# A decoder layer on one core: the second attention laid out in 12 slots per batch

## The edit

The maxima of a batch are 12 units in place of 21 products. For each block of 500 keys, three units are pairs of products of 64 rows, one on partitions 0 to 63 (heads 0 to 7) and one on partitions 64 to 127 (heads 8 to 15), into two neighbouring banks, which one reduction reads; the fourth unit is a single product of what is left over. Units run over the border of periods (`unit`). The weights `xk` and `xv` are multiplied by a centring matrix, so that the context is only scaled: its mean and shift are no longer subtracted. The scale comes from four small VectorE operations on the statistics and one power on GpSimd; VectorE applies it, in three pieces of four chunks. Of the rotation, ScalarE copies the keys with their offset to SBUF, VectorE shuffles the copy, and GpSimd multiplies and adds; ScalarE rounds the high part, which GpSimd made before. Keys, values and turned context share one bank. The context is padded to 128 partitions and loaded in three pieces per batch; the queries' DRAM copy has its axes in the order in which they are read, and the high part also stays in SBUF, where the maxima read it. The sums are stored once per two batches. Removed lines that stand in the kernel above are mostly left out here.

```diff
+def variance(dve, at, n, whole):
+    stats, d, v = at["stats"], at["apart"][:], at["square"][:]
+    done = VAR_STEPS * n
+    dve.wait_ge(at["stats_made"], NC * (n + 1))
+    dve.tensor_tensor(d, stats[:, :, 1], stats[:, :, 4], ALU.subtract).then_inc(at["var_made"], 1)
+    if whole:
+        positive(dve, at["rstd_made"], n)
+    dve.tensor_tensor(v, stats[:, :, 2], stats[:, :, 5], ALU.add).then_inc(at["var_made"], 1)
+    dve.wait_ge(at["var_made"], done + 2)
+    dve.scalar_tensor_tensor(out=d, in0=d, scalar=float(D // 4), in1=d, op0=ALU.mult, op1=ALU.mult)\
+       .then_inc(at["var_made"], 1)
+    dve.wait_ge(at["var_made"], done + 3)
+    dve.scalar_tensor_tensor(out=v, in0=v, scalar=float(D * EPS_LN), in1=d, op0=ALU.add, op1=ALU.add)\
+       .then_inc(at["var_made"], 1)
 def inverse_deviation(pool, at, n):
+    pool.wait_ge(at["var_made"], VAR_STEPS * (n + 1))
+    positive(pool, at["xn_made"], NB * n)
+    pool.tensor_tensor(at["rstd"][:], at["square"][:], at["power"][:], ALU.pow).then_inc(at["rstd_made"], 1)
+def normalise_context(dve, at, n, half, r):
+    if r == 0:
+        dve.wait_ge(at["rstd_made"], n + 1)
+    x = at["xin"][0:CH, half, PIECE * r:PIECE * (r + 1), :]
+    dve.tensor_tensor(x, x, strided(at["rstd"][:, PIECE * r:PIECE * (r + 1)], [[1, PIECE], [0, D]]), ALU.mult)\
+       .then_inc(at["xn_made"], 1)
...
-                if n == 21:
-                    act.wait_ge(start["rstd_made"], RSTD_STEPS)
-                    for c in range(NC):
-                        at = start["xin"][:, 0, c, :]
-                        act.activation(at, at, ACT.Identity, bias=start["shift"][:, c:c + 1],
-                                       scale=start["rstd"][:, c:c + 1]).then_inc(start["xn_made"], 1)
...
+        BV, BX, BK = 4, 5, 6
+        LAST_ROWS = NH // 2 * T % 128
+        NPAIR = NH // 2 * T // 128
+        UNIT_AT = 5
...
+        def unit(p, c):
+            return (p + 2, c - UNIT_AT) if c >= UNIT_AT else (p + 1, c + NU - UNIT_AT)
...
+            def next_context(i, n, r):
+                positive(sp, xT_made, NB * (seq(i, n) - 2) + r + 1)
+                piece = slice(PIECE * r, PIECE * (r + 1))
+                sp.dma_start(xin[:, n % 2, piece, :], ctx_in[seq(i, n), :, piece]).then_inc(ctx_got[n % 2], 16)
...
+                    if c in (2, 4, 6, 8) and live(i, p + 1):
+                        stack_keys(i, p + 1, c // 2 - 1)
+                    if c == 8 and live(i, p + 1):
+                        negated_maxima(i, p + 1)
+                    if c in (0, 3, 5) and live(i, p + 4) and (not isinstance(i, int) or p + 4 >= 2):
+                        next_context(i, p + 4, (0, 3, 5).index(c))
+                    if c == 7 and live(i, p + 2):
+                        next_queries(i, p + 2)
+                    if c == 1 and (p - 1) % 2 and live(i, p - 1):
+                        sums(i, p - 1)
...
             def keys(i, n, r):
+                if r == 0:
+                    pe.wait_ge(xT_out, NB * (seq(i, n) + 1))
                 if r == 1:
+                    positive(pe, v_out, NB * seq(i, n))
+                if r == 2:
                     positive(pe, m_made, seq(i, n))
+                if r:
+                    pe.wait_ge(k_out, NB * seq(i, n) + r)
+                pe.matmul(psum[:, BX, 0:KB], prep["xk"][:], xT[:, n % 2, r * KB:(r + 1) * KB],
                           start=True, stop=True).then_inc(k_made, 1)
...
+            def maxima(i, n, u):
+                r, m = divmod(u, NPAIR + 1)
+                cols = slice(r * KB, (r + 1) * KB)
                 if m == 0:
                     pe.wait_ge(k_hi, NB * seq(i, n) + r + 1)
+                if u == 0:
+                    pe.wait_ge(qm_made, seq(i, n) + 1)
+                if u == NPAIR:
+                    pe.wait_ge(ql_made, 2 * (seq(i, n) + 1))
+                positive(pe, g_red, NU * seq(i, n) + u)
+                if m < NPAIR:
+                    q = qmax[:, n % 2, :, :].rearrange("p h q -> p (h q)")
+                    for a in range(2):
+                        half, at = slice(64 * a, 64 * a + 64), 128 * m + LAST_ROWS * a
+                        mm = pe.matmul(psum[:, BK + a, 0:KB], q[half, at:at + 128], khi[half, n % 2, cols],
+                                       start=True, stop=True)
+                else:
+                    mm = pe.matmul(psum[:, BK, 0:KB], last[:, n % 2, :], khi[:, n % 2, cols], start=True, stop=True)
+                mm.then_inc(g_made, 1)
...
+                    if c in (0, 4, 8) and live(i, p + 2):
+                        keys(i, p + 2, c // 4)
+                    if 1 <= c <= 3 and live(i, p + 1):
+                        vals(i, p + 1, c - 1)
+                    if c >= 9 and live(i, p + 3):
+                        turn(i, p + 3, c - 9)
+                    n, u = unit(p, c)
+                    if live(i, n):
+                        maxima(i, n, u)
                     if c == 0 and live(i, p - 1):
                         values(i, p - 1, NC - 1)
                     if c > 0 and live(i, p):
                         values(i, p, c - 1)
+                    if c == 6 and live(i, p + 1):
                         pe.wait_ge(g_max, seq(i, p + 1) + 1)
...
+            def offset_keys(i, n, r):
+                act.wait_ge(k_rot, NB * seq(i, n) + r + 1)
+                positive(act, k_crossed, NB * seq(i, n) + r)
+                act.activation(kb[:], psum[:, BX, 0:KB], ACT.Identity, bias=prep["off"][:, 2:3]).then_inc(k_out, 1)
...
+            def round_keys(i, n, r):
+                act.wait_ge(k_sum, NB * seq(i, n) + r + 1)
+                if r == 0:
+                    positive(act, stack_got[n % 2], 16 * 3 * NG * pair(i, n))
+                    positive(act, g_made, NU * (seq(i, n) - 1))
+                act.copy(khi[:, n % 2, r * KB:(r + 1) * KB], kt[:, r, 0, :]).then_inc(k_hi, 1)
...
+            def last_queries(i, n):
+                act.wait_ge(qm_made, seq(i, n) + 1)
+                positive(act, g_made, NU * (seq(i, n) - 1))
+                q = qmax[:, n % 2, :, :].rearrange("p h q -> p (h q)")
+                for a, at in ((0, 128 * NPAIR), (1, 0)):
+                    half = slice(64 * a, 64 * a + 64)
+                    act.copy(last[half, n % 2, half], q[half, at:at + LAST_ROWS]).then_inc(ql_made, 1)
...
-                    n, step = (p + 3, c - 9) if c >= 9 else (p + 2, c + 3)
-                    if step < NC // 2 and later(i, n):
-                        act.wait_ge(rstd_made, RSTD_STEPS * (seq(i, n) + 1))
-                        for t in (2 * step, 2 * step + 1):
-                            at = xin[:, n % 2, t, :]
-                            act.activation(at, at, ACT.Identity, bias=shift[:, t:t + 1], scale=rstd[:, t:t + 1])\
-                               .then_inc(xn_made, 1)
...
+                    if c == 5 and live(i, p + 2):
+                        last_queries(i, p + 2)
+                    if c in (3, 7, 11) and live(i, p + 2):
+                        round_keys(i, p + 2, c // 4)
...
+            def reduce(i, n, u):
+                r, m = divmod(u, NPAIR + 1)
+                dve.wait_ge(g_made, NU * seq(i, n) + u + 1)
+                if u == 0:
+                    positive(dve, g_max, seq(i, n))
+                if m < NPAIR:
+                    dve.tensor_reduce(strided(mx[:], [[(NPAIR + 1) * NB, 2]], m * NB + r), psum[:, BK:BK + 2, 0:KB], AX.X,
+                                      ALU.max).then_inc(g_red, 1)
+                else:
+                    dve.tensor_reduce(mx[:, NPAIR, r:r + 1], psum[:, BK, 0:KB], AX.X, ALU.max).then_inc(g_red, 1)
+            def rotate(i, n, r):
+                t, rope = kt[:, r, :, :], tab[:, :, r * KB:(r + 1) * KB]
+                dve.wait_ge(k_made, NB * seq(i, n) + r + 1)
+                positive(dve, k_split, NB * (seq(i, n) - 1) + r + 1)
+                dve.scalar_tensor_tensor(out=t[:, 0, :], in0=psum[:, BX, 0:KB], scalar=prep["off"][:, 2:3],
+                                         in1=rope[:, 0, :], op0=ALU.add, op1=ALU.mult).then_inc(k_rot, 1)
+                dve.wait_ge(k_out, NB * seq(i, n) + r + 1)
+            def cross(r):
+                dve.stream_shuffle(mask=partner, out=kt[:, r, 1, :], in_=kb[:]).then_inc(k_crossed, 1)
...
+                for c in range(NC):
+                    n, u = unit(p, c)
+                    if c in (0, 4, 8) and live(i, p + 2):
+                        rotate(i, p + 2, c // 4)
+                    if live(i, n):
+                        reduce(i, n, u)
+                    if c in (0, 4, 8) and live(i, p + 2):
+                        cross(c // 4)
+                    if c == 4 and live(i, p + 1):
+                        dve.wait_ge(g_red, NU * (seq(i, p + 1) + 1))
+                        dve.tensor_reduce(mx1[:], mx[:], AX.X, ALU.max).then_inc(g_max, 1)
+                    if 1 <= c <= 3 and later(i, p + 3):
+                        statistics(i, p + 3, 6 + 2 * (c - 1))
+                    if c == 3 and later(i, p + 3):
```

(95 more changed lines are left out.)

323 lines of the change are left out of this document (100 added, 223 removed).

## The program it belongs to

```python
# x: (32, 56, 128), ctx: (32, 1500, 128); 16 heads of 8
q_in  = layernorm(x,   gamma, beta)
kv_in = layernorm(ctx, gamma, beta)
q = rope(heads(q_in  @ Wq.T))
k = rope(heads(kv_in @ Wk.T))
v =      heads(kv_in @ Wv.T)
scores = q @ k.T * 8 ** -0.5 + temporal_bias(56, 1500)
attended = softmax(scores) @ v
```

## Baseline

| | |
|---|---|
| time, median of 3 runs | 1248.46 us (1247.2 to 1257.05) |
| profiled execution: time, span | 1248.52 us, 1245.5 us |
| TensorE (PE), weight loads (PEld) busy | 1006.6 us (81%), 716.0 us (57%) |
| VectorE (DVE) busy | 917.3 us (74%) |
| ScalarE (ACT) busy | 702.0 us (56%) |
| GpSimd (POOL) busy | 798.8 us (64%) |
| granted TensorE clock, mean | 0.902 |
| DMA packets | 97930, 168.95 MB |

### Profiler output for the unedited kernel

One profiled execution on the slowest core, in us unless ns is written; L12 is line 12 of the kernel. 1 busy time (PEld: TensorE's weight loads), 2 busy tenths in 40 slices (PEclk: granted clock), 3 DMA queues, 4 the chain that ended last, 5 costly groups with the idle time before them and its releaser, 6 DMA issues. The chain is left out here.

```text
span 1245.5 us, 33600 instructions
## 1 busy us (share of the span) xinstructions
PE 1006.6 (81%) x11080; PEld 716.0 (57%) x11080; DVE 917.3 (74%) x2383; ACT 702.0 (56%) x1160; POOL 798.8 (64%) x974
## 2 busy tenths in 40 slices
PE   6884269999999999999999999999999996730660
PEld 4443136666666666666666666666666764730450
DVE  7353488989988989998999999899899870570015
ACT  5443036766666677666667776666776654220322
POOL 6432187888777888877888887788878750107150
PEclk9876578999999999999999999999999998855685
DMA  7100545666676666666766666776666553801114
GB/s 201 51 16 30 107 100 144 153 162 168 169 175 157 156 150 156 165 168 175 169 155 152 155 162 173 169 171 157 149 157 161 145 150 120 277 0 36 40 30 96
DMA packets 97930, 168.95 MB, mean 136 GB/s; under 512 B 50058, under 2 KB 69946, under 8 KB 97368
## 3 DMA queue, kind: packets, MB, share of 16 engines
q1 hardware_dynamic: 95640, 165.07, 53.3%
q0 software_dynamic: 1664, 2.31, 0.7%
q10 hardware_dynamic: 576, 0.92, 0.2%
HBM read 80.90 MB, written 13.95 MB: 76 GB/s over the span
## 5 line engine op out<-in xcount | busy, mean ns | idle before, releaser
L1131 DVE TENSOR_REDUCE b_mx<-psum 128x1 f32<-128x500 f32 x672 | 434.0, 668 | 64.2 <-PE psum L1038 63.6
L1085 ACT ACTIVATE b_prob<-psum 125x896 f32<-125x896 f32 x384 | 352.4, 918 | 90.0 <-PE psum L986 80.2
L1038 PE MATMUL psum<-b_khi,b_qmax 128*128 128x500 f32 x672 | 310.5, 468 | 26.9 <-POOL b_khi L1218 17.1
L986 PE MATMUL psum<-b_qstack,b_stack 123*125 123x224 f32 x1536 | 245.8, 282 | 46.1 <-DMA b_qstack<-bias_nodes 27.3
L986 PEld LDWEIGHTS psum<-b_qstack,b_stack 123*125 123x125 f32 x1536 | 216.4, 190 | 77.6 <-DMA b_qstack<-bias_nodes 34.7
L969 PE MATMUL psum<-b_prob,cross_vx 125*32 125x112 f32 x6144 | 227.7, 266 | 0.7 <-ACT b_prob L1085 0.5
L969 PEld LDWEIGHTS psum<-b_prob,cross_vx 125*32 125x32 f32 x6144 | 134.7, 109 | 132.2 <-issue 124.5
L1038 PEld LDWEIGHTS psum<-b_khi,b_qmax 128*128 128x128 f32 x672 | 128.4, 191 | 91.0 <-issue 56.1
L1096 ACT ACTIVATE xin<-xin,ctx_shift,ctx_rstd 125x128 f32<-125x128 f32 x372 | 161.6, 487 | 21.3 <-POOL ctx_shift L189 21.3
L1199 POOL TENSOR_TENSOR b_qstack<-b_qs,ct 96x896 fp32r<-96x896 f32 x96 | 158.6, 1678 | 0.0
L1222 POOL TENSOR_TENSOR b_klo<-b_k,b_khi 128x500 fp32r<-128x500 f32 x96 | 128.5, 1339 | 13.8
(11 more groups left out here) (208 smaller groups left out, 1085.5 us busy)
## 6 DMA issues: line engine op xcount, KB each, us to landing
b_stack<-b_khi SPq DMA_DIRECT2D x256, 187.5 KB, 3.4
b_qstack<-bias_nodes SPq DMA_DIRECT2D x384, 91.0 KB
b_stack<-b_klo SPq DMA_DIRECT2D x128, 187.5 KB, 3.6
xin<-ctx_in SPq DMA_DIRECT2D x32, 672.0 KB
c_w<-w SPq DMA_DIRECT2D x2, 2048.0 KB, 11.8
o_sums<-b_o SPq DMA_DIRECT2D x32, 112.0 KB, 2.4
c_o<-o_sums SPq DMA_DIRECT2D x4, 896.0 KB, 7.5
b_qs<-xq_split SPq DMA_DIRECT2D x96, 28.0 KB, 1.7
```

Of the source, the lines that this page charges most:

```text
L986: mm = pe.matmul(psum[0:CH, 2 * (c % 2) + g // 2, GC * (g % 2):GC * (g % 2 + 1)], stack[0:97 + 2 * HAT, n % 2, g, c * CH:(c + 1) * CH], qs ...
L1038: pe.matmul(psum[:, BK[j % 2], 0:KB], qmax[:, n % 2, :, :].rearrange("p h q -> p (h q)")[:, m * 128:(m + 1) * 128], khi[:, n % 2, r * KB:( ...
L1085: act.activation(prob[:, c % 3, :].rearrange("p (a c) -> p a c", a=2), psum[0:CH, 2 * (c % 2):2 * (c % 2) + 2, 0:HALF], ACT.Exp).then_inc( ...
L1131: dve.tensor_reduce(mx[:, j % NMX, j // NMX:j // NMX + 1], psum[:, BK[j % 2], 0:KB], AX.X, ALU.max).then_inc(g_red, 1)
```

## Timing with the edit

The kernel now needs 6.3% more time.

The changed kernel takes 1329.98 us (median, 1323.1 to 1331.25) against 1248.49 us before: 1.063 times the time, 95% interval 1.059 to 1.067. It is 81 us slower.

What follows compares the result with a forecast made beforehand. TensorE was taken as the first limit of the second attention, VectorE as the second. Batches of 26.5 us for 27.2 give 22 us over 32 batches, and 6 us go outside the loop: 1248.5 - 22 - 6 = 1220 us, range 1172 to 1258.

Steps and rivals of the forecast that it cites:

- about 3 us a batch go, and TensorE's work is near 23 us: TensorE, second attention: 21 maxima products of 0.46 us become 9 side-by-side pairs and 3 singles, about 3 us a batch less.
- I walk through the twelve slots to 26 to 27 us: Second attention's batch, VectorE and TensorE ending last by turns: say 26.5 us from 27.2, 22 us off over 32 batches.
- Both new waits: Unit's product waits for the last unit's reduction (one buffer); VectorE waits for ScalarE's key copy before reducing, three times a batch.
- The case given as the strongest against the forecast: Second attention: scaling collides with GpSimd each time and the single buffer costs a wait in every slot; 28 us a batch, 1268 us.
- The prices of VectorE's work: Per batch: double reductions about 1.15 us each, context's scaling 3.8 us on; VectorE relieved by under 3 us in all.
- Outside the loop: Before the second attention: 4.72 us of scaling leaves ScalarE, first maxima skip a late query load, small stores cost some; 6 us off.

## Looking back

### Why the prediction was wrong

**Forecast 1220 us, measured 1329.98 us.** Two causes of nearly equal size make the kernel slower than before: TensorE's clock falls in two of every four batches, and at full clock a batch of the new layout takes 28.8 us where one took 27.2. With useless products in TensorE's idle stretch the clock stays whole, and the loop over the batches falls from 937.7 to 898.9 us: 38.8 us are the clock and what it brings about. 39.6 us are left over the 859.3 us of the kernel before. In a full-clock batch TensorE is busy for 25.7 us and stands for 3.0, before for 25.9 and 1.3: the change took almost no work from TensorE and made it stand longer.

**The step that failed: "about 3 us a batch go, and TensorE's work is near 23 us".** That sum put two 64-row products side by side in place of two 128-row products of 0.46 us each. They do run side by side: a pair takes 0.49 us from its start to its end. The maxima's own busy time fell as forecast, from 9.6 us a batch (105.4 us in 11) to 6.5 with the clock whole (50.8 us of pairs and 24.1 us of singles in about 11.5 batches). But the records of neighbouring products overlap, and TensorE's busy time as a whole fell by 0.2 us a batch, not 3. With the wait for ScalarE's copy moved and the scaling on ScalarE, the kernel was run with pairs and with 21 single products: TensorE is busy for 25.7 and 26.2 us a batch, and a slot in which it never stands takes 2.45 and 2.49 us. A single product adds 0.33 to 0.40 us from its start to the next, and the product ahead of a pair takes 0.97 us where it takes 0.80 ahead of a single one. The price of 0.46 us was the length of a record, not what it adds. The batch takes 27.9 us with pairs and 27.8 with single products: the 0.5 us are lost again by standing. The Trainium skill, page "TensorEngine Tiling (Array Packing)", section "Gotcha 1: PSUM Pressure", says that row tiles write to different PSUM banks; the trace agrees, each pair fills both and its reduction reads 1000 columns. That TensorE stands longer with pairs because both banks are then one buffer is argued, not shown.

**The walk, "I walk through the twelve slots to 26 to 27 us": off by 2.3 us a batch at full clock, for the same reason.** 26.5 us with 23 us of TensorE's work leave 3.5 us of standing, and 3.0 were measured. Both new waits had been named, and as a sum they were about right; the work was 2.7 us too small. At full clock the standstills are 1.3 us for the reduction behind ScalarE's copy of the keys, 0.7 us for two other reductions, 0.6 us for the bank of keys and values. In slots 2 and 3 TensorE is full (2.45 us) and VectorE stands for 0.85 us in each; behind slot 4 TensorE stands for VectorE. Taking away one cost of VectorE moved the standing: with the wait for ScalarE's copy moved a full-clock batch takes 28.9 us, with the scaling on ScalarE 28.6, with both 27.9. Moving the values products (that make the values) to slots 2, 5 and 7 as well and, where they or the turning of the context must wait for their bank, behind the pair, takes it to 27.1 us: 1240.6 us, 0.990 times the time before (0.986 to 0.993), with TensorE busy for 26.0 us and standing for 1.2. The case given as the strongest against the forecast (the scaling beside GpSimd each time, a wait in every slot: 28 us a batch, 1268 us) was nearer: without the falls of the clock it is 28.8 us and 1290 us.

**The prices of VectorE's work: right.** 1.20 us a double reduction (forecast 1.15), 3.6 us for three scaling pieces (3.8). VectorE's busy time fell from 91% of the stretch to 78%. But the scaling's price depends on what GpSimd does: a piece takes from 0.67 to 2.2 us. In the four kernels with the scaling on VectorE and a reduction for each bank, the second piece takes 1.6 to 2.2 us in every batch, and TensorE stands up to 2.5 us behind it.

**The step that was missing: the clock.** The forecast took full clock for granted because the stretch before had it, at 95% busy. VectorE reduces behind ScalarE's copy of the keys, TensorE stands 1.33 us for that reduction, and in two batches of four the granted clock then goes from its upper to its lower level, 2.4 to 1.2 GHz, for 6.8 us; such a batch takes 30.9 us. Moving that one wait brought the time at the lower level from 126.6 us of the loop to 11.6 and the kernel to 1297.5 us, with no gain at full clock.

**Outside the loop: no gain is seen, small.** 6 us less were forecast. In the profiled executions the first exponential comes 3.5 us later than before and the end is unchanged. Its causes were not tried.

**What stays open.** Why TensorE loses 0.17 us ahead of a pair was not tried. A buffer of two pairs, four banks, was not tried, since eight banks are all in use. Giving the two banks free one by one costs 59 us; the trace shows the scaling piece of 2.2 us, a standstill of 2.47 us behind it and the clock falling then, but at full clock it is priced by one batch alone (30.4 us): with the useless products in slot 5 the clock fell all the same. That the slow scaling piece and not the split itself costs this is likely from the trace, and the split was not run with the scaling on ScalarE. Why the clock falls in only two batches of four after the same standstill was not tried.

### What to carry to other kernels

Price a product by what it adds from its start to the next start in a stretch where the engine is full, and not by the length of its record: 3 us a batch by the one were 0.5 by the other. When two engines hand one buffer to and fro, go through the slots with the handover in them; here taking one cost away moved the wait to the next slot, and two together paid 0.9 us a batch. Put the product that another engine waits for ahead of any product that itself must wait for a bank. When a change adds waits, ask where TensorE will stand still: here a standstill of 1.33 us cost 2.1 us through the clock in the batches in which it fell, and five useless products in it gave back 39 us.

### What the runs showed of the hardware

- The granted clock fell in two batches of four after a standstill of 1.33 us that all batches have, and came back after 6.8 us; at the lower level 16 products of probabilities and values took 0.97 us in place of 0.59.
- A pair of 64-row products of 500 columns added 0.42 to 0.43 us from its start to the next product's, a 128-row product 0.33 to 0.40; eight products of 128 columns took 0.97 us to the start of a pair behind them and 0.80 to that of a 128-row product.
- VectorE's scaling of 125 x 512, with two SBUF operands, took 0.67 us at its shortest, and 2.21 us beside a GpSimd operation of 1.70 us that had started 0.03 us before it. The Trainium skill, page "SBUF — State Buffer", section "Who interferes with whom", says that a VectorE instruction with two SBUF inputs contends with a GpSimd instruction that reads SBUF, and that the order of issue decides who waits. The trace agrees: the scaling ended 0.54 us after the GpSimd operation, a little less than its 0.67 us alone.
- GpSimd's power of 12 columns took 2.28 us; the multiplications of the same width before took 0.21 us each.
- ScalarE's scaling of 125 x 128 took 0.40 us with a scale alone (44.6 us over 132, mean 397 ns), 0.49 us with scale and bias before.
